# An adaLN attention and mixture-of-experts layer: modulation weights in interleaved halves, four reorderings of loads and additions, and a transpose moved inside a product

### Which function is being tuned?

```python
mod = (_silu(L0_c) @ L0_wmod).reshape(L0_c.shape[0], 6, 1, -1)     # c: 4 x 512, wmod: 512 x 3072
sa, ca, ga, sb, cb, gb = (mod[:, 0], mod[:, 1], mod[:, 2], mod[:, 3], mod[:, 4], mod[:, 5])
...
h = _layernorm(x, axis=-1) * (1 + ca) + sa                         # x: 4 x 512 x 512
x = x + ga * attention(h, Wq, bq, Wk, bk, Wv, bv, Wo, bo)          # causal, 16 heads of 128
h = _layernorm(x, axis=-1) * (1 + cb) + sb
# 8 routed experts of 352 (top 2 of them per token), and two shared ones of 352
x = x + gb * ffn(h, gate_weight, w_gate, w_up, w_down, sw_gate, sw_up, sw_down)
```

### What was edited?

- The weights of modulation pieces 3 and 2 are loaded as four DMAs instead of two: chunks 0 and 1 of both pieces, then chunks 2 and 3 of both. PE waits for the first pair ahead of chunk 0 and for the second ahead of chunk 2.
- SP issues the load of the first shared expert's down weights right after the store of the first batch's last rows is issued, instead of after that store has landed and one load of rows.
- POOL's third addition of a shared result (`shared_y(3)`) comes after the first two row tiles of batch 2 instead of ahead of them.
- The load of the rows of job Z0 (into the third buffer, `xt_third`) is issued near the end of the routed slots instead of ahead of the first one.
- For the last tile PE transposes its hidden rows after the first chunk of the down product of the tile before it, with the two parts of the result in buffers of their own; DVE makes the low part ahead of one addition instead of behind it.
- In the last attention step ACT does the fourth row tile of batch 0 after the second output part instead of before it.

```diff
--- before.py
+++ after.py
@@ -75,6 +75,7 @@
 SCALE = float(1.0 / np.sqrt(np.float32(P)))
 MASKED = -(2.0 ** 100)
 EPS = 1e-5
+assert NJ % 2 == 1
 assert CH * NCH == NX * WE and NSLOT % 2 == 1 and R0 % 2 == 0 and NB1 % 2 == 0 and F == sum(FK)
 
 
@@ -560,6 +561,12 @@
 
         block = ctx.enter_context(nc.Block())
 
+        def ht_buffers(m):
+
+            if isinstance(m, int) and m == NJ - 1:
+                return xt_hi[:, 1], xt_lo[:, 1]
+            return ht_hi[:, :, :], ht_lo[:, :, :]
+
         def wait_apart(eng, *waits):
 
 
@@ -657,8 +664,10 @@
             sp.dma_start(bk_c[:, :], bk).then_inc(const_ld, 16)
             sp.dma_start(bv_c[:, :], bv).then_inc(const_ld, 16)
             sp.dma_start(stage[2], wq_v[:, :, 0:D]).then_inc(wq0_ld, 16)
-            mod_weights(3, mod_early[:, 0])
-            mod_weights(2, mod_early[:, 1])
+            for half_, done in enumerate((modw_ld[3], modw_ld[2])):
+                chunks_ = slice(2 * half_, 2 * half_ + 2)
+                for k, m in enumerate((3, 2)):
+                    sp.dma_start(mod_early[:, k, chunks_, :], wmod_v[:, chunks_, m * D:(m + 1) * D]).then_inc(done, 16)
             sp.dma_start(xs[1], x_t[:, TT:2 * TT, :]).then_inc(x_ld[0], 16)
             sp.wait_ge(mod_full, 1)
             raw_weights(0)
@@ -870,9 +879,9 @@
                     load_xr(tail)
                     load_shared(1, WU, WD)
                     store_h2(0, 2, TT)
+                    load_shared(2, WD, WE)
                     sp.wait_ge(h2_st, 32)
                     load_xin(2)
-                    load_shared(2, WD, WE)
                     load_xin(3)
 
             walk_steps(sp, step)
@@ -964,13 +973,13 @@
                 sp.wait_ge(*finished(i))
                 sp.dma_start(out_t[:, GATHER[i], :], acc[:, GATHER[i], :]).then_inc(out_st, 16)
 
-            sp.wait_ge(xt_st, 16 * NB2)
-            sp.dma_start(xt_of(Z0, 0).bitcast(F32).rearrange("p w c n -> p (w c n)"), xt_d[0]).then_inc(loaded_xt(Z0)[0], 16)
             routed(0, 0)
             routed(1, 1)
             with sp.Fori(1, NSLOT // 2) as j:
                 for k in range(2):
                     routed(j * 2 + k, k)
+            sp.wait_ge(xt_st, 16 * NB2)
+            load_xt(Z0)
             load_xt(Z0 + 1)
             routed(NSLOT - 1, 0)
             load_xt(Z0 + 2)
@@ -1203,9 +1212,9 @@
             c_seed_of(2)
             shared_y(2)
             c_pre(3, range(2, TT))
-            shared_y(3)
             c_rows(2, 0)
             c_rows(2, 1)
+            shared_y(3)
             shared_y(4)
             c_rows(2, 2)
             c_rows(2, 3)
@@ -1514,12 +1523,12 @@
                 o_part(0)
                 if not last:
                     exps(0, n + 1)
-                else:
-                    c_rows(0, 3)
                 o_part(1)
                 if not last:
                     exps(1, n + 1)
                     normalise(0, n + 1)
+                else:
+                    c_rows(0, 3)
 
             def store_xt(n, s):
 
@@ -1563,8 +1572,9 @@
 
             def ht_part(m):
                 act.wait_ge(ht_full, m + 1)
+                hi, _ = ht_buffers(m)
                 for f in range(FC):
-                    ins = act.activation(ht_hi[0:FK[f], f, :], bank[3][0:FK[f], f * P:(f + 1) * P], ACT.Copy)
+                    ins = act.activation(hi[0:FK[f], f, :], bank[3][0:FK[f], f * P:(f + 1) * P], ACT.Copy)
                 ins.then_inc(ht_hi_ok, 1)
 
             def y_part(m, s):
@@ -1635,7 +1645,7 @@
             def mod_piece(m, w, to):
 
                 if m != 1:
-                    pe.wait_ge(modw_ld[m], {5: 32, 4: 48}.get(m, 16))
+                    pe.wait_ge(modw_ld[m], {5: 48, 4: 64}.get(m, 16))
                 if m in MOD_FREE:
                     pe.wait_ge(*MOD_FREE[m])
                 for c in range(DC):
@@ -1671,9 +1681,10 @@
             for i in range(1, TT):
                 transposes(0, i)
             for m in (3, 2):
-                pe.wait_ge(modw_ld[m], 16)
                 pe.wait_ge(*MOD_FREE[m])
             for c in range(DC):
+                if c % 2 == 0:
+                    pe.wait_ge(modw_ld[(3, 2)[c // 2]], 32)
                 for k in range(2):
                     ins = pe.matmul(bank[6 + k][32 * k:32 * k + B, :], c_silu[:, c, :], mod_early[:, k, c, :],
                                     start=(c == 0), stop=(c == DC - 1))
@@ -1942,6 +1953,15 @@
                                        h_mid[:, s, f * P:f * P + FK[f]], ident[:, :])
                 ins.then_inc(ht_full, 1)
 
+            def down_chunks(m, s, chunks_):
+
+                hi, lo = ht_buffers(m)
+                for f in chunks_:
+                    for k, (a, w) in enumerate(((hi, w_hi), (hi, w_lo), (lo, w_hi))):
+                        ins = pe.matmul(bank[4 + s][:, :], a[0:FK[f], f, :], w[0:FK[f], wcol(0, WD + f * D, D)],
+                                        start=(f == 0 and k == 0), stop=(f == FC - 1 and k == 2))
+                return ins
+
             def down(m, s, wofs, free, at=WD):
                 pe.wait_ge(ht_ok, m + 1)
                 if free:
@@ -2043,11 +2063,20 @@
                     nxt=r + 1 < NSLOT, gathered=r + 1 < NSLOT, ahead=lambda: next_offset(r + 1))
             pe.wait_ge(w_ld[0], 32 * (E // 2 + 1))
             job(Z0, 1, 0, at[NSLOT - 1], nxt=False, free=(y_ev, NSLOT - 2))
-            for n in range(Z0 + 1, NJ):
+            for n in range(Z0 + 1, NJ - 1):
                 k = n - Z0
                 job(n, n % 2, 0, 0, nxt=False, free=(y_ev, NSLOT + k - 2) if k < 3 else (y_gb, R0 + k - 2))
-            turn_mid(NJ - 1, (NJ - 1) % 2)
-            down(NJ - 1, (NJ - 1) % 2, 0, (y_gb, R0 + NB2 - 2))
+            half(NJ - 1, 0, 0, 0, False)
+            turn_mid(NJ - 2, 1)
+            half(NJ - 1, 0, 0, 1, False)
+            pe.wait_ge(ht_ok, NJ - 1)
+            pe.wait_ge(y_gb, R0 + NB2 - 3)
+            down_chunks(NJ - 2, 1, [0])
+            turn_mid(NJ - 1, 0)
+            down_chunks(NJ - 2, 1, [1, 2]).then_inc(y_full, 1)
+            pe.wait_ge(ht_ok, NJ)
+            pe.wait_ge(y_gb, R0 + NB2 - 2)
+            down_chunks(NJ - 1, 0, range(FC)).then_inc(y_full, 1)
 
 
         @block.vector
@@ -2423,9 +2452,10 @@
 
             def ht_part(m):
                 dve.wait_ge(ht_hi_ok, m + 1)
+                hi, lo = ht_buffers(m)
                 for f in range(FC):
-                    ins = dve.tensor_tensor(ht_lo[0:FK[f], f, :], bank[3][0:FK[f], f * P:(f + 1) * P],
-                                            ht_hi[0:FK[f], f, :].bitcast(F32), ALU.subtract)
+                    ins = dve.tensor_tensor(lo[0:FK[f], f, :], bank[3][0:FK[f], f * P:(f + 1) * P],
+                                            hi[0:FK[f], f, :].bitcast(F32), ALU.subtract)
                 ins.then_inc(ht_ok, 1)
 
             def gb_row(b):
@@ -2711,8 +2741,8 @@
             a, gb = h2[:, (NT - 1) % TT, :], mods[:, B - 1, 3, :]
             combine(NT - 1)
             link(dve.tensor_tensor(a, a, gb, ALU.mult))
+            ht_part(NJ - 1)
             link(dve.tensor_tensor(acc[:, NT - 1, :], acc[:, NT - 1, :], a, ALU.add))
-            ht_part(NJ - 1)
             both(NT - 2)
             dve.wait_ge(y_full, NJ)
             link(dve.tensor_tensor(a, bank[4 + (NJ - 1) % 2][:, :], gb, ALU.mult))
```

### What does the profiler show before the change?

The page is one execution under the profiler, slowest core; times in us unless marked ns, Lnnn a source line. Parts: engine busy times, 40 slices in busy tenths (PEclk is TensorE's granted clock), DMA queues, the critical chain, the costliest instruction groups (busy, mean ns, idle before and its releaser), DMA issues.

```text
span 1524.5 us, 29262 instructions
## 1 busy us (share of the span) xinstructions
PE 1502.2 (99%) x8812; PEld 1340.2 (88%) x8812; DVE 983.0 (64%) x2213; ACT 729.5 (48%) x1733; POOL 713.5 (47%) x767
## 2 busy tenths in 40 slices
PE   8999999999999999999999999999999999999997
PEld 4788888887999999999999999988999899999986
DVE  5977666677777777777777777785458322222258
ACT  4532222346666666666666666663332233333323
POOL 1113333446766665666565665769822211111054
PEclk9999999999999999999999999999999999999999
DMA  9336555577858486666757485746543555765576
GB/s 321 125 139 228 193 194 193 210 265 239 252 171 247 141 255 184 202 182 208 216 164 231 145 244 165 234 161 225 196 163 140 199 201 190 282 233 194 195 230 226
DMA packets 205600, 311.92 MB, mean 205 GB/s; under 512 B 80641, under 2 KB 142465, under 8 KB 198609
## 3 DMA queue, kind: packets, MB, share of 16 engines
q1 hardware_dynamic: 198400, 287.04, 56.6%
q0 software_dynamic: 5680, 18.62, 4.1%
q10 hardware_dynamic: 1440, 5.24, 0.9%
HBM read 189.97 MB, written 120.88 MB: 204 GB/s over the span
## 4 chain that ended last, share of the span: by engine, by line
PE 85%; DMA 4%; POOL 4%; DVE 3%; issue 2%; ACT 1%; SPq 1%; POOLq 0%; another core or an unknown queue 0%; ACTq 0%; DVEq 0%
PE bank L1624 45%; PE bank L1738 17%; PE bank L1853 7%; PE bank L1805 7%; PE bank L1836 4%; PE bank L1907 2%; PE bank L1941 1%; DMA h<-slot_results,pos_i 1%; DMA mod_early<-wmod 1%; POOL acc L1071 1%; POOL acc L1069 1%; DMA keys<-k_ring 1%; DMA ffn_rows<-h 1%; DMA w<-experts_lo 0%; DMA xr<-x 0%
## 5 line engine op out<-in xcount | busy, mean ns | idle before, releaser
L1624 PE MATMUL bank<-w,xt 128*128 (+2 forms) x1608 | 287.5, 327 | 0.3 <-ACT gate_s L1552 0.2
L1624 PEld LDWEIGHTS bank<-w,xt 128*128 128x128 f32 x1608 | 261.9, 188 | 6.6 <-DVE xt L2271 0.6
L1448 ACT ACTIVATE prob<-prob,row_inv 128x128 f32<-128x128 f32 (+3 forms) x256 | 137.3, 560 | 78.5 <-DVE row_inv L2308 78.3
L2427 DVE TENSOR_TENSOR ht_lo<-bank,ht_hi 128x128 fp32r<-128x128 f32 (+1 forms) x213 | 48.4, 282 | 181.0 <-ACT ht_hi L1567 176.4
L1436 ACT ACTIVATE prob<-bank,neg_max 128x128 f32<-128x128 f32 (+3 forms) x256 | 133.8, 526 | 42.3 <-DVE neg_max L2300 42.1
L1624 PE MATMUL bank<-wv_hi,h_hi 128*128 128x256 f32 x512 | 147.1, 287 | 0.0
L1624 PE MATMUL bank<-w,ht_hi 128*128 (+3 forms) x426 | 138.7, 406 | 6.8 <-DVE ht_lo L2427 5.9
L1624 PE MATMUL bank<-wv_hi,h_lo 128*128 128x256 f32 x512 | 144.7, 283 | 0.0
L1624 PE MATMUL bank<-wv_lo,h_hi 128*128 128x256 f32 x512 | 144.7, 283 | 0.0
L1248 POOL DMA_INDIRECT xin<-ffn_rows,slot_tokens x39 | 39.8, 1019 | 185.1 <-PE bank L1907 181.4
L2295 DVE TENSOR_REDUCE row_max<-bank 128x1 f32<-128x128 f32 (+3 forms) x256 | 119.7, 488 | 6.6
(11 more groups left out here) (252 smaller groups left out, 3882.7 us busy)
## 6 DMA issues: line engine op xcount, KB each, us to landing
keys<-k_ring SPq DMA_DIRECT2D x64, 512.0 KB, 3.2
ch_raw<-wexp SPq DMA_DIRECT2D x128, 170.0 KB, 3.2
experts_hi<-ch_hi SPq DMA_DIRECT2D x128, 170.0 KB, 2.6
experts_lo<-ch_lo SPq DMA_DIRECT2D x128, 170.0 KB, 2.8
w<-experts_hi SPq DMA_DIRECT2D x9, 2176.0 KB, 7.8
w<-experts_lo SPq DMA_DIRECT2D x9, 2176.0 KB, 14.5
q_transposed<-q_out SPq DMA_DIRECT2D x64, 256.0 KB, 2.1
k_even<-keys SPq DMA_DIRECT2D x16, 1024.0 KB, 5.7
```

Of the source, the lines that this page charges most:

```text
L1448: ins = act.activation(part, part, ACT.Copy, scale=row_inv[:, h, r:r + 1])
L1624: ins = pe.matmul(dst, a, m, start=(k == 0), stop=(k == last))
```

### How long did it take before?

| | before |
|---|---|
| median of 3 runs | 1524.89 us (1524.53 to 1525.71) |
| the profiled execution's own time | 1526.7 us |
| its span | 1524.5 us |
| PE busy | 1502.2 us (99%) |
| DVE busy | 983.0 us (64%) |
| ACT busy | 729.5 us (48%) |
| POOL busy | 713.5 us (47%) |
| DMA | 311.92 MB, 205 GB/s over the span |
| granted TensorE clock | 0.998 of full |

### Did it help?

The edit hardly moved the run time (-0.35%).

| | before | after |
|---|---|---|
| median of 6 runs | 1525.28 us (1524.53 to 1526.49) | 1519.90 us (1518.95 to 1522.65) |
| ratio to before, 95% interval | | 0.9965 (0.9955 to 0.9975) |
| span of the profiled execution | 1524.5 us | 1516.8 us |
| PE busy | 1502.2 us | 1501.2 us |
| granted TensorE clock, mean | 0.998 | 0.999 |

The kernel is 5.4 us faster. The two spans differ by 7.7 us; the last of the experiments' paragraphs shows that about 2 us of that belong to the one profiled execution of before.

What follows compares the result with a forecast made beforehand. PE, busy 99% of the span, was taken to bound the kernel, so only its waits could be won. 2.6 + 0.6 + 0.7 + 0.7 = 4.6 us off 1524.9 gave 1520.3 us, range 1519.0 to 1522.5.

Steps and rivals of the forecast that it cites:

- start: Modulation products at the kernel's start: half of them (2.65 us) runs while the second half of the weights lands; 2.6 us.
- down weights: Feed-forward part: PE waits until 1041.06 for down weights, low parts are ready at 1040.43; 0.6 us to win.
- rows: Feed-forward part: moving a 1.3 us addition behind POOL's row preparation covers the 0.68 us wait and PE's 0.6 lead; 0.7 us.
- gather: First gather: PE idles 1.32 us while the moved load's 512 KB is in flight beside it; without it about 0.7 us won.
- end: Kernel's end: PE's 2.06 us wait shrinks, but DVE works without a break from 1515.02 to 1522.1; nothing gained.
- What was let through: Behind the start: DVE's chain waits for PE or ACT too, so the full 2.6 us was passed on.
- The moved load: Third slot's load, issued near 1444.2, should land near 1447.5, ahead of its use at 1448.3.
- The rival: Start's 2.6 us given back before 60 us, late third-slot load holds PE 1.5 us: near 1525.5 us; within 0.2% 0.19, slower 0.02.

Runs made afterwards that it cites:

- rows alone: Kernel before with only down weights sooner, third addition behind batch 2's rows and ACT's fourth row tile later: 1523.14 us, ratio 0.9987.
- PE kept busy: Kernel before plus four unread PE products of zeros where PE stood 4.15 us, weights still in two whole pieces: 1522.60 us, ratio 0.9983.

### Why was the prediction right in its sum, and where its steps missed?

The forecast was 1520.3 us (range 1519.0 to 1522.5), from terms of 2.6 (start), 0.6 (down weights), 0.7 (rows), 0.7 (gather) and 0 (end) us. The median is 1519.9 us against 1525.3 before.

The main cause of the measured gain is the start: with the interleaved halves alone the kernel took 1522.4 us, ratio 0.9979 (0.9969 to 0.9989), or 3.2 of the 5.4 us; in traces 2.2 to 2.5 us of it can be followed. The wait for the weights overlaps the first half of their products, and PE, which now stands 1.3 and 0.7 us instead of 4.2, does them at full clock. With the down weights, the addition and ACT's order alone it took 1523.1 us (2.0 us less); with the moved load alone (1524.6 us) and with the last tile's part alone (1525.1 us) it can't be told from the kernel before.

- **The start: the size was right, the reason half wrong.** I took half of the 5.30 us of products as the gain by overlap. But 5.30 us was not the work of these products. After 4.15 us without work PE's granted clock was down to 0.50 in them; with four products of zeros in the gap, and the weights arriving when they did, they took 3.60 us, and the next product started 1.66 us sooner. Half of the work is 1.9 us, and of that 0.63 us goes into a new wait for DVE's low parts: they come at about 23.4 us, as I had read, but PE is there at 22.9 and not at 23.7. Clock (1.66) and overlap (1.2) together give 2.85 us, of which 2.2 to 2.5 us are left at 100 us in the traces that have the halves. The Trainium skill, page "TensorE: Matmul & The Clock Gate", section "Part 1: The HAM clock gate (the "warmup" mystery)", has the gate at two levels, 1.2 and 2.4 GHz, set by how busy the engine has been. The trace agrees: 0.50 after the idle time, 1.00 with the gap filled.
- **What was let through.** That the rest of the first stage would pass the gain on held: PE was 2.85 us ahead at 24 us and 2.42 at 100 us. The 0.4 us are lost near 29 us, where PE now waits for the second batch's normalised rows.
- **A term was left out: ACT's order.** The forecast has nothing for the fourth row tile behind the second output part, though the diff has it. That part gives 0.9 us in each of the three traces that have it (PE's lead over before grows by 0.90 to 0.93 us between 1024 and 1035 us) and changes by 0.02 us or less in the four that don't. PE's 0.63 us wait for `o_lo` stood in the trace of before.
- **Down weights and rows: 1.3 forecast, about 0.6 measured.** I took the low parts as ready 0.6 us before the down weights, whatever else moves. The down weights' wait went, but one of 0.5 us for the low parts took its place, 0.4 us less than before; with ACT's order changed it is 0.51 to 0.55 us in all three traces, without it 0.32 us in the two that show it, so that order seems to delay the low parts, which no run isolates. And moving one addition of 1.3 us did not clear the wait for the rows (0.68 to 0.52 us). The forecast asked it to cover that wait and 0.6 us of PE's lead. But PE came 3.5 us sooner at 1071 us, and POOL had the rows of batch 2 ready 3.8 us sooner (their store was issued at 1072.78 against 1076.56): 1.3 by the reorder and 2.5 that it already had. So PE had gained 1.0 us on POOL, not 0.6, with the wait of 0.68 more than the 1.3 us cover.
- **The gather: mechanism right, size 0.7 where it is 1.3.** With the load moved alone, PE's wait of 1.32 us disappears (shift -1.38 us); in the whole change the gather lands after 3.77 us instead of 5.03. The Trainium skill, page "DMA: Bandwidth & Descriptors", section "Queues, rings and completion order", says that each DMA engine alternates between the queues it has work for. By that a gather on POOL's queue and a load on SP's slow each other down. The traces agree: the gather lands after 5.0 to 5.2 us in all five traces with the load beside it, and after at most 3.8 us in the three without.
- **The moved load: ahead of its use by nothing, not by 0.8 us.** The forecast had it land 3.3 us after its issue. In the whole change it took 4.47 us, landed 0.09 us before the first product that reads it, and PE lost 0.4 us; in the two other traces with the load moved PE lost nothing. The rival, a load so late that PE stands 1.5 us, did not come.
- **The end: nothing, as forecast.** With the last tile's part alone the ratio was 1.0001 (0.9991 to 1.0010). PE's wait fell from 2.06 to 0.85 us, but DVE's last chain takes 7.07 us after and 7.08 before.

The terms as the traces show them, 2.4 + 0.9 + 0.6 + 1.3 + 0 = 5.2 us, or 4.8 us with the 0.4 us that the moved load cost, fit the timed 5.4 us (3.8 to 6.9 by the interval of the ratio). That my sum of 4.6 us was close was in part luck: a forgotten term and one too small made up for two that were too large.

### What carries over to other kernels?

Before you take a row's duration as work, look at the granted clock of that stretch: products behind a long wait may be running at half speed. Then filling the gap can pay even with useless work: here four products of zeros brought the next real product forward by 1.66 us. Go through every hunk of a diff and look for the wait that it could touch, also the one that seems to be mere tidying. When a change makes the main engine come sooner, add up all that it gained upstream, and all that the producer gained, before you say that a producer beside it is now early enough. And compare two single traces stretch by stretch with a third: a difference that every variant shows belongs to the baseline's trace.

### What did the runs show of the hardware that I had not expected?

- After 4.15 us without work PE's granted clock was 0.50 over 3.4 us in the trace of before; 3.9 us of idle time did the same with the load alone. The half-speed stretch did not always lie wholly on the products behind the wait: they took 5.30, 4.89, 5.30 and 4.97 us in the four traces that have the wait. With waits of 1.32 and 0.74 us around the halves the clock stayed at 1.00.
- The same can come behind shorter idle time: in the last product after 1.84 and 2.14 us (load alone, rows alone), not after 2.06 us (before). Idle time alone did not decide it.
- The timed executions of one kernel spread by more than most terms here: 33 runs of the kernel before lay between 1522.3 and 1529.0 us. Part of that goes with the mean granted clock, which each run lists: the six runs at 0.996 took 1528.2 us on average, the 18 at 0.998 and 0.999 took 1524.9. None of the 33 was at 1.000, but 7 of 11 with the halves alone and 5 of 10 with PE kept busy were. That may be why both gained more in the timing than in their traces; no run shows where the clock fell in an execution that was not profiled. Between 380 and 410 us, where nothing was changed, the traces shift against before by anything from -0.8 to +1.0 us.
